# Attention and deformable convolution on one core: the order of small reads on VectorE and ScalarE beside the taps

## The diff under test

In the lists, the transposes of maxima (`due`) go from the front of a unit's list to its end. VectorE reads the first entry of the list, where it is a maximum, ahead of the low parts of P. ScalarE reads Q and K ahead of the y hats, and transposed maxima behind them. At the start of the taps ScalarE writes M's high parts before unit 1's x hats. The copy of y out of PSUM goes from the second chunk of its unit to the first.

```diff
@@ slot_fills
-        convs[u], due = due, []
-        convs[u] += made[:2]
+        convs[u] = made[:2]
         made = made[2:]
         count = 2 if u < 5 else 4
-        convs[u] += maxima[:count]
+        convs[u] += maxima[:count] + due
...
+def early_read(u, start):
+
+    return CONV_FILL[u][:1] if start and CONV_FILL[u][0][0] == "max" else []
@@ ScalarE, taps
                     hats_y(0)
+                    for c in range(ring(reach)):
+                        m_halves(0, c)
                     if reach == NEAR_OFF:
                         hats_x(1)
-                    for c in range(ring(reach)):
-                        m_halves(0, c)
...
                         for c in range(per_unit(reach)):
                             nu, nc = ahead(u, c, reach)
+                            if u == Y_AT and c == 0:
+                                y_out_of_psum(b, 0)
...
-                            if u == Y_AT and c == 1:
-                                y_out_of_psum(b, 0)
...
-                        if reach == NEAR_OFF and u + 2 < UNITS:
-                            hats_y(u + 2)
                         for n, name in enumerate(beside(u, not final)):
-                            read_chunk(name, sec, b + 1)
+                            if name[0] == "qk":
+                                read_chunk(name, sec, b + 1)
...
+                        if reach == NEAR_OFF and u + 2 < UNITS:
+                            hats_y(u + 2)
+                        for name in beside(u, not final):
+                            if name[0] == "maxT":
+                                read_chunk(name, sec, b + 1)
@@ VectorE, taps
+                            if u == Y_AT and c == 0:
+                                y_out_of_psum(b, 0)
...
-                            if u == Y_AT and c == 1:
-                                y_out_of_psum(b, 0)
...
+                        early = early_read(u, not final)
+                        for name in early:
+                            read_chunk(name, sec, b + 1)
                         for t in range(CT):
                             dve.wait_ge(p_hi, p_0 + (u * CT + t + 1))
...
                         for n, name in enumerate(beside(u, not final)):
-                            read_chunk(name, sec, b + 1)
+                            if name not in early:
+                                read_chunk(name, sec, b + 1)
```

## The program it belongs to

```python
x = x + _L0_conv_ref(_gn(x), w_qkv, w_proj, b_proj)
x = x + _L1_conv_ref(_gn(x), proj_w, proj_b, off_w, off_b, mask_w, mask_b, gamma, beta)

def _L0_conv_ref(x, w_qkv, w_proj, b_proj):
    qkv = tokens @ w_qkv.T
    ...
    attn = softmax(einsum('bhnd,bhmd->bhnm', q, k) * SCALE)
    out = einsum('bhnm,bhmd->bhnd', attn, v)
    ...
    return out @ w_proj.T + b_proj

def _L1_conv_ref(x, ...):
    offset = clip(_conv(x, off_w, off_b), -8, 8)
    mask = 2.0 * sigmoid(_conv(x, mask_w, mask_b))
    # for each of 9 taps: four corners around the shifted position, bilinear weights times mask
    p = corner(...) + corner(...) + corner(...) + corner(...)
    y = einsum('bckhw,ock->bohw', p, w) + b
    ...
    return gelu((y - mean) * rsqrt(var + 1e-05) * gamma + beta)
```

## Where the time went without the edit

| | before |
|---|---|
| median of 3 runs | 3371.19 us |
| profiled execution: its time / its span | 3379.06 / 3377.0 us |
| granted TensorE clock, mean | 0.975 |
| busy: PE / DVE / ACT / POOL | 90% / 65% / 55% / 37% |
| L1683 PE convolution matmuls | 950.5 us busy, 16.3 us idle before |
| L1662 PE sampling matmuls | 660.3 us busy, 53.5 us idle before, 45.8 of it for ACT MHL L1050 |
| L1488 PE scores for the maxima | 382.0 us busy, 120.6 us idle before, 71.3 of it for DVE MXP L1200 |
| L1200 DVE maxima | 667.4 us busy, mean 685 ns |

### Its profile

How to read it: one execution, slowest core, us unless ns; L and a number is a source line. 1 busy time by engine, 2 the same in 40 slices (tenths; PEclk the granted TensorE clock), 3 DMA queues, 4 the chain that set the end, 5 groups by cost and what they waited for, 6 DMA issues and landing times.

```text
span 3377.0 us, 80540 instructions
## 1 busy us (share of the span) xinstructions
PE 3024.2 (90%) x31994; PEld 1819.3 (54%) x31994; DVE 2200.7 (65%) x3579; ACT 1871.3 (55%) x3116; POOL 1253.6 (37%) x1209
## 2 busy tenths in 40 slices
PE   5899989999899989999899999999989998997793
PEld 3455555555555555556555555555555555553562
DVE  5775677756776577756768567776677656654334
ACT  4355554665555654756547555465555565453664
POOL 0352334523354332733337223462325433242341
PEclk9899999999999999999999999999999999998896
DMA  3002220022101321012210221002210121101427
GB/s 136 20 2 86 76 66 22 4 103 76 48 22 39 94 60 38 22 69 78 64 40 3 86 76 59 29 2 96 79 54 22 39 71 63 39 22 72 149 76 287
DMA packets 75929, 210.32 MB, mean 62 GB/s; under 512 B 10109, under 2 KB 10237, under 8 KB 68945
## 3 DMA queue, kind: packets, MB, share of 16 engines
q1 hardware_dynamic: 70720, 160.86, 14.6%
q10 hardware_dynamic: 3168, 30.93, 2.3%
q0 software_dynamic: 1584, 12.58, 0.9%
HBM read 168.72 MB, written 35.49 MB: 60 GB/s over the span
## 4 chain that ended last, share of the span: by engine, by line
PE 46%; issue 18%; POOL 15%; DVE 8%; ACT 7%; DMA 4%; DVEq 0%; POOLq 0%; ACTq 0%; SPq 0%
PE R L1683 16%; POOL PL L766 13%; PE R L1662 11%; PE G L1488 5%; PE G L1455 5%; PE R L1533 3%; DVE MXP L1200 3%; PE R L1610 2%; DVE M L1384 2%; ACT P L1079 2%; ACT MHL L1050 1%; DMA P<-positions_scratch 1%; DVE P L1408 1%; ACT HYB L1038 1%; PE R L1551 1%
## 5 line engine op out<-in xcount | busy, mean ns | idle before, releaser
L1683 PE MATMUL R<-P,WALL 128*128 128x512 f16 x3888 | 950.5, 381 | 16.3 <-issue 16.3
L1200 DVE TENSOR_REDUCE MXP<-G 128x1 f32<-128x512 f32 x997 | 667.4, 685 | 346.2 <-PE G L1488 336.0
L766 POOL TENSOR_TENSOR PL<-P 128x1024 f16<-128x1024 f32 x263 | 610.5, 2327 | 491.4 <-ACT P L949 488.8
L790 POOL TENSOR_TENSOR MHL<-M,MHL 128x280 f16<-128x280 f32 (+2 forms) x576 | 376.0, 665 | 1048.3 <-ACT MHL L1050 1044.5
L1662 PE MATMUL R<-MHL,XB 128*128 128x240 f16 (+14 forms) x7776 | 660.3, 235 | 53.5 <-ACT MHL L1050 45.8
L949 ACT ACTIVATE P<-R 128x1024 f32<-128x1024 f32 x512 | 521.3, 1023 | 251.2 <-PE R L1533 251.0
L1662 PEld LDWEIGHTS R<-MHL,XB 128*128 128x128 f16 x7776 | 569.5, 98 | 151.8 <-issue 48.6
L1683 PEld LDWEIGHTS R<-P,WALL 128*128 128x128 f16 x3888 | 380.1, 98 | 438.2 <-issue 28.6
L1050 ACT ACTIVATE MHL<-M 128x280 f16<-128x280 f32 (+2 forms) x576 | 218.6, 395 | 686.6 <-DVE M L1384 633.7
L1272 DVE TENSOR_TENSOR PL<-P 128x1024 f16<-128x1024 f32 x249 | 450.5, 1814 | 103.1 <-ACT P L949 103.1
L1488 PE MATMUL G<-QK,QZ 112*128 112x512 f16 x997 | 382.0, 389 | 120.6 <-DVE MXP L1200 71.3
(11 more groups left out here) (143 smaller groups left out, 2824.2 us busy)
## 6 DMA issues: line engine op xcount, KB each, us to landing
P<-positions_scratch SPq DMA_DIRECT2D x288, 256.0 KB, 3.2
PM<-positions_scratch SPq DMA_DIRECT2D x144, 256.0 KB, 3.1
X<-x SPq DMA_DIRECT2D x8, 1536.0 KB, 6.7
x_scratch<-X SPq DMA_DIRECT2D x7, 1536.0 KB, 5.1
y_scratch<-XP ACTq DMA_DIRECT2D x7, 1536.0 KB, 5.4
XA<-x ACTq DMA_DIRECT2D x6, 1536.0 KB, 6.9
P<-wd SPq DMA_DIRECT2D x9, 576.0 KB, 4.9
WALL<-y_scratch SPq DMA_DIRECT2D x3, 1536.0 KB, 7.3
```

Source lines behind the costliest of these rows:

```text
L766: pool.tensor_tensor(PL[:, s % P_BUFS, :], P32[:, s % P_BUFS, :], high_view(s), ALU.subtract).then_inc(p_low_pool, 1)
L1200: dve.reduce_max(MXP[:, name[1] % 2, n // 2, n % 2:n % 2 + 1], chunk(sec, name)[:, :], AX.X).then_inc(dve_read, 1)
L1683: last = pe.matmul(R6[:, CT + ct, :], WALL[:, w:w + 128], PHL[:, u % 2, part // 2, t, :], start=(u % TAPS == 0 and n < CT), stop=(u % TAPS ...
```

## Expected

TensorE was taken to bound the taps. Waits of 8.4 + 4.6 + 1.0 + 0.8 = 14.8 us a batch gave 104 us, less a tenth about 94 us: 3277 us, between 3262 and 3310 us.

## On the chip

The edit saved 4.4% of the run time.

The changed kernel takes 3224.76 us (median of 4 runs, 3220.4 to 3227.09) against 3371.98 us of the kernel before (4 runs): ratio 0.9557, 95% interval 0.9545 to 0.9569. That is 147 us less, where 94 us were forecast; it lies outside the range of 3262 to 3310 us.

The account below looks back on a forecast made before the run.

Parts of the forecast that it names:

- TensorE bounds the taps, and all it still waits for there is a bank of the two small ones: In the taps: TensorE is busy 90% of the span and still waits only for a free small bank.
- Reading the first maximum ahead of the low parts of P fits a gap of VectorE and takes 8.4 us of waits a batch: Beside the convolution: a 0.69 us read fits VectorE's 1.22 us gap, delays nothing; nearly all of 8.4 us goes.
- The transposes of the maxima, at the end of a unit's list, give nobody a bank to wait for, which takes 4.6 us a batch: In the taps: transposes at the unit's end leave nobody waiting for a bank; most of 4.6 us goes.
- ScalarE reads Q and K ahead of the y hats, which takes 1.0 us a batch: In the taps: the earlier read frees banks 2.2 us sooner, taking the 1.0 us wait for a K part.
- M's high parts (M are the products that the sampling weights come from) written ahead of unit 1's x hats give 0.8 us a batch: Start of the taps: TensorE waits 2.88 us for M's high parts; about 0.8 us of it can be had.
- The sum of 14.8 us a batch, less a tenth for waits behind: Over seven batches that fill: 14.8 us each, 104 us in all; less a tenth for new waits, about 94 us.

## Review

### Why the prediction was too small

The main cause of the measured gain is the one forecast: TensorE no longer waits for a free one of two PSUM banks beside the convolution. Its waits for the readers of these banks fell from 120.6 to 13.3 us over the kernel. A second wait that the change removes, 16.3 us for the copy of y out of PSUM, was not in the sum at all, nor was the time in which TensorE ran at half clock (granted 1.2 GHz instead of 2.4). The forecast was 94 us (3277 us) and the measurement 147 us.

- **TensorE bounds the taps, and all it still waits for there is a bank of the two small ones**: the first half is right, the second is not. The other engines kept their busy times within 0.5%, and TensorE's idle time fell from 352.8 to 227.6 us. But in every batch it also stood 2.1 us (1.6 us in the last) for ScalarE to copy y out of other banks.
- **Reading the first maximum ahead of the low parts of P fits a gap of VectorE and takes 8.4 us of waits a batch**: right. The gap of 1.22 us became 0.29, the read of 0.69 and 0.25 us, and the waits for maxima fell from 71.3 to 11.7 us. With this early read alone taken out of the changed kernel it took 3319.4 us, 94 us more; no other part costs as much when it is undone.
- **The transposes of the maxima, at the end of a unit's list, give nobody a bank to wait for, which takes 4.6 us a batch**: right, with the size too small. The waits fell from 36.6 to 1.6 us; they were 5.1 us in batch 1, and only batch 0 had been read. With the transposes in front again the kernel took 3274.4 us, 53 us more.
- **ScalarE reads Q and K ahead of the y hats, which takes 1.0 us a batch**: right in kind, and half the size. Batch 1 waited 1.9 us where batch 0, which had been read, waited 1.0, behind sampling matmuls that ran at half clock there and so brought TensorE to the bank later. With the y hats in front again the kernel took 3243.5 us, 20 us more.
- **M's high parts (M are the products that the sampling weights come from) written ahead of unit 1's x hats give 0.8 us a batch**: the wait did shrink, and that the size came near is luck. It fell by 1.1 to 1.6 us a batch, but a new wait of 0.8 us, for the low parts of unit 0's samples, took back more than half, and in the last batch all of the 2.6 us. With M behind the hats again the kernel took 3232.2 us, 8 us more (uncertain by several us); its batches without a stretch at half clock took only 0.2 and 0.4 us more, so most of the 8 us is such stretches, which came in five of seven batches.
- **The sum of 14.8 us a batch, less a tenth for waits behind**: this is the step that failed. The timelines show 19.8 us a batch (247.0 to 227.2 us in the taps of batch 1), and 21.4 us with the shorter wait for M, which stands ahead of the first sampling matmul. The largest thing left out was in the diff. The copy of y out of PSUM moved ahead of the x hats of unit 12; before, TensorE stood 2.1 us a batch for it, 16.3 us over all eight batches. The page has this as idle time of the convolution matmuls for "issue", and no engine is named there. Put back alone, it took the changed kernel to 3252.9 us, 28 us more; moved alone in the kernel before, it gave 3351.3 us, 23 us less (17 to 28). Second, the rows of batch 0 stood for all seven batches, 14.0 us of bank waits where batch 1 has 8.7 + 5.1 + 1.9 = 15.7. Third, behind some waits of about 2 us and more came a stretch of 3.4 us at 1.2 GHz, one in each of seven batches before and none in the taps of those batches after. Fourth, the waits for maxima cost about 0.15 us each beyond their rows. The deduction of a tenth, 10 us, had no row behind it; what appeared behind the old waits was 0.8 us a batch.

The missing 53 us, as an estimate from these rows: 16.3 us for the copy of y, 9.3 us more of bank waits than the 98 us that batch 0's rows gave, 10.4 us for the tenth, less 3.2 us for M (3.2 us of waits gone with the new one taken off, where 6.4 had been counted), and 11.4 us for the seven stretches (1.7 us for each of six, 1.2 us for that of batch 0). About 9 us remain, by subtraction; the waits' cost beyond their rows is the likely part of it, and no run here splits it further.

The 19.8 us of batch 1 add up in the same way: 8.7 + 5.1 + 1.9 + 2.1 = 17.8 us of waits gone, less 1.0 us of waits left or new, plus 1.7 us for the stretch at half clock; the 1.3 us that remain are about 0.1 us for each of 14 waits, an estimate by subtraction. The parts undone one by one cost 94 + 53 + 28 + 20 + 8 = 203 us, more than the 147 us together. Without the early read, the units whose list began with a transpose wait for maxima too (12 waits a batch, where the kernel before had 9). And the five kernels have 26 stretches at half clock in the taps of their first seven batches between them (7, 7, 5, 5 and, without the early read, 2), where the kernel before has 7 in all, so that the same 1.7 us are counted up to four times.

Not settled: what decides whether a wait brings a stretch at half clock. Its length alone does not. In the taps they were found behind waits of 1.96 to 2.2 us, at the start of the taps behind 2.5 to 3.3 us, and once, with the early read taken out, behind one of 1.75 us. But in the kernel before the waits of 2.75 to 3.23 us for M in batches 1 to 6 have none behind them, nor has the wait of 2.1 us for y's copy, and in one program some batches have one and others do not.

### What to carry to other kernels

Where one engine is busy nine tenths of the time and works through short, fixed lists with the others, a read that fits into another engine's idle time is worth its whole wait: 0.69 us of VectorE, put into a gap of 1.22 us, took away a wait of TensorE of 0.75 to 1.34 us in nine units of a batch. Price each move in a diff against the rows of the waits, and look up at what instant the other engines finish when a row gives only "issue". The Trainium skill, "Perfetto Trace Analysis", section Optimization Strategy, says that the same gap repeating on the engine that should be saturated can mean too little SBUF or PSUM for the next tile. The wait of 0.75 to 1.34 us in nine units of batch 0 was such a gap, each time for one of two PSUM banks, and the order of the reads closed it without another buffer. And read a later batch as well as the first.

### What the runs showed of the hardware

A wait of some 2 us in an otherwise dense stretch can cost nearly twice its length. In the taps with Q and K behind the y hats, the same program took 230.7 us in batches where the granted clock fell to 1.2 GHz for 3.4 us behind the wait of 2.07 us, and 229.0 us in one where it did not: 1.7 us, half of the stretch. The changed kernel, with no wait above 1.8 us in the taps of its first seven batches, shows a granted clock of 1.00 through all seven. Batch 1 (us, busy time of PE, PEld, DVE, ACT and POOL, then the granted clock, DMA share and GB/s):

```profile
680.30:907.60 227.30, 226.08 (x1700) 141.89 (x1700) 163.43 (x310) 133.80 (x274) 72.96 (x106) 1.00 0.21 67
```

A stretch costs less where a wait for another engine stands behind it. With the early read taken out, batch 4 has its stretch at the start of the taps and takes 241.1 us, only 0.35 us more than batch 3: its 54 sampling matmuls take 5.55 us, and the wait of 0.83 us for the low parts of unit 0 is gone. In the kernel before with y's copy moved alone, the wait for the K part is 0.3 to 0.5 us behind such a stretch and 1.9 us without one.
